# Layer 1 of a four-layer graph network: 128x128 score matmuls against pairs with 128x64 weights

**Trace summary.** The page is one execution under the profiler, slowest core; times in us unless marked ns, Lnnn a source line. Parts: engine busy times, 40 slices in busy tenths (PEclk is TensorE's granted clock), DMA queues, the critical chain, the costliest instruction groups (busy, mean ns, idle before and its releaser), DMA issues.

```text
span 1675.9 us, 49239 instructions
## 1 busy us (share of the span) xinstructions
PE 1456.7 (87%) x21124; PEld 1033.7 (62%) x21124; DVE 1265.2 (75%) x1675; ACT 1053.3 (63%) x1301; POOL 265.6 (16%) x254
## 2 busy tenths in 40 slices
PE   4799948999999999994389988999999988899894
PEld 4444423333333333332389988899989988888893
DVE  6649875676876876875469887889887887788784
ACT  6422216666666666653478777879777876687681
POOL 0005440000000000001102212122212211221111
PEclk6699978999999999996599999999999999999997
DMA  9123000000000000000100111100111101110001
GB/s 232 58 94 121 29 0 1 1 1 1 1 1 0 0 0 1 1 1 1 51 14 17 28 28 28 28 15 17 29 28 28 39 17 28 41 40 15 28 15 26
DMA packets 80090, 46.27 MB, mean 28 GB/s; under 512 B 69276, under 2 KB 69532, under 8 KB 77720
## 3 DMA queue, kind: packets, MB, share of 16 engines
q1 hardware_dynamic: 78984, 42.08, 9.4%
q10 hardware_dynamic: 912, 1.28, 0.3%
HBM read 39.03 MB, written 4.33 MB: 26 GB/s over the span
## 4 chain that ended last, share of the span: by engine, by line
issue 20%; PE 19%; POOL 5%; DVE 4%; ACT 4%; POOLq 0%; DVEq 0%; ACTq 0%
PE banks L1102 11%; PE banks L1106 7%; ACT z L1202 3%; POOL bias L1013 2%; DVE mp L1375 2%; POOL st L1042 1%; PE banks L1112 1%; DVE vf L1302 1%; POOL st L1038 1%; PE banks L1065 0%; POOL tops L1016 0%; ACT uv L1176 0%; PE banks L1077 0%; POOL tt L1031 0%; ACT v L1162 0%
## 5 line engine op out<-in xcount | busy, mean ns | idle before, releaser
L1102 PE MATMUL banks<-v,mp 128*128 128x130 f16 (+1 forms) x8192 | 706.6, 215 | 86.4 <-DVE mn L1383 38.3
L1102 PEld LDWEIGHTS banks<-v,mp 128*128 128x128 bf16 x8192 | 530.7, 98 | 93.5 <-DVE mn L1383 39.6
L1106 PE MATMUL banks<-v,mask_t 128*128 128x65 f16 x6144 | 566.1, 195 | 10.6 <-issue 10.2
L1106 PEld LDWEIGHTS banks<-v,mask_t 128*128 128x128 bf16 x6144 | 485.4, 98 | 15.1 <-issue 14.7
L1202 ACT ACTIVATE z<-si,bias 128x2048 bf16<-128x2048 f32 x240 | 472.4, 1993 | 0.0
L836 DVE TENSOR_TENSOR pm<-e,mask_t 128x1024 f32<-128x1024 f32 x256 | 302.4, 1223 | 127.3 <-ACT e L733 124.3
L733 ACT ACTIVATE e<-banks 128x1024 f32<-128x1024 f32 x256 | 248.6, 1022 | 178.1 <-PE banks L655 177.9
L1375 DVE TENSOR_TENSOR mp<-z,mask_t 128x2048 bf16<-128x2048 bf16 x240 | 292.7, 1222 | 43.2 <-ACT z L1202 25.3
L603 PE MATMUL banks<-pm,xv 128*64 128x512 f32 x1024 | 247.5, 605 | 0.0
L655 PE MATMUL banks<-xa 128*128 128x512 f16 x512 | 196.2, 383 | 1.7 <-ACT xb L706 1.3
L655 PE MATMUL banks<-xb,xa 128*128 128x512 f16 x512 | 195.3, 381 | 0.0
(11 more groups left out here) (174 smaller groups left out, 1711.2 us busy)
## 6 DMA issues: line engine op xcount, KB each, us to landing
si<-s_i_rows SPq DMA_DIRECT2D x16, 1024.0 KB, 5.1
stage<-in_adj SPq DMA_DIRECT2D x12, 1024.0 KB, 5.2
x_rows<-in_x SPq DMA_DIRECT2D x8, 512.0 KB, 5.3
out_x<-x_rows SPq DMA_DIRECT2D x8, 512.0 KB, 4.5
stage<-in_adj SPq DMA_DIRECT2D x4, 768.0 KB, 4.6
a<-in_a ACTq DMA_DIRECT2D x1, 1024.0 KB, 5.7
stage<-in_adj SPq DMA_DIRECT2D x4, 224.0 KB, 4.7
s_i_rows<-h SPq DMA_DIRECT2D x16, 8.0 KB
```

The costliest lines, as they stand in the source:

```text
L1102: nc.tensor.matmul(acc[:, 0:lead.shape[1]], a, lead, start=(jt == 0 and half == 0 and it % 3 == 0), stop=False, skip_group_check=True)
L1106: mm = nc.tensor.matmul(acc[:, W1:2 * W1], m, w[:, 4 + half, :], start=False, stop=False, skip_group_check=True)
```

**Old kernel.**

- median of 3 executions: 1680.6 us
- lowest, highest: 1676.38, 1682.2 us
- span of the profiled execution: 1675.9 us
- PE busy over the span: 1456.7 us (87%)
- DVE, ACT busy over the span: 1265.2 us (75%), 1053.3 us (63%)
- score matmuls (line 655): 1024, mean 383 and 381 ns
- pv matmuls (line 603): 1024 records for 512 instructions, mean 605 ns

**Task.**

```python
def _L1_gnn_ref(input, adj):
    scale = 1.0 / math.sqrt(64)
    scores = jnp.einsum('bnd,bmd->bnm', input, input) * scale
    masked = jnp.where(adj > 0, scores, -1000000000000.0)
    attn = jax.nn.softmax(masked, axis=-1)
    return jnp.einsum('bnm,bmd->bnd', attn, input)

x = _layernorm(x + _L0_gnn_ref(x, L0_gnn_W, L0_gnn_a, adj), axis=-1)
x = _layernorm(x + _L1_gnn_ref(x, adj), axis=-1)
x = _layernorm(x + _L2_gnn_ref(x, adj, L2_gnn_W, L2_gnn_a), axis=-1)
x = _layernorm(x + _L3_gnn_ref(x, adj, L3_gnn_W, L3_gnn_a), axis=-1)
```

**Change tried.** Each score matmul is replaced by two. The first uses 64 columns of the weights and writes partitions 0 to 63 of the bank, the second uses the other 64 and writes partitions 64 to 127; both read the same 512 moving columns. There are then 16 score matmuls in a step in place of 8. Everything else is as before.

```diff
                         for nb in (0, 1):
                             for xm in (xa, xb):
-                                mm = nc.tensor.matmul(S[h][:, 512 * nb:512 * nb + 512],
-                                                      xa[:, par, P * mt:P * mt + P],
-                                                      xm[:, par, 1024 * h + 512 * nb:1024 * h + 512 * nb + 512],
-                                                      start=(xm is xa), stop=(xm is xb))
+                                for part in (0, D):
+                                    mm = nc.tensor.matmul(S[h][part:part + D, 512 * nb:512 * nb + 512],
+                                                          xa[:, par, P * mt + part:P * mt + part + D],
+                                                          xm[:, par, 1024 * h + 512 * nb:1024 * h + 512 * nb + 512],
+                                                          start=(xm is xa), stop=(xm is xb))
                         mm.then_inc(qk_done, 1)
```

**After the run.** Run time went down by 1.0%.

The changed kernel takes 1662.77 us (median of 5 executions, 1659.4 to 1669.95) against 1682.1 us for the kernel before (median of 5, 1676.38 to 1686.3). The ratio is 0.9896, with a 95% interval of 0.9868 to 0.9923, so the gain is 19 us by the medians and 17 us by the ratio (0.0104 x 1682), and between 13 and 22 us by the interval (0.0077 x 1682 and 0.0132 x 1682).

The account below looks back on a forecast made before the run. The prediction took TensorE to bound layer 1; the score stream would cost the same and 72 steps would each save 0.20 us of width changes, 14 us in all, giving 1667 us, range 1652 to 1692.

Parts of the forecast that it names:

- TensorE sets the pace of layer 1: Layer 1: TensorE busy 98.78 of 100 us, VectorE 77.34 and ScalarE 63.61, so both have room for a shorter step.
- pairs of narrow matmuls cost nothing: Layer 1's score matmuls: two 64-column matmuls for different partition halves run together in 0.22 us, one full matmul's pace.
- a plain step gains 0.20 us: Layer 1's borders between scores and pv: width changes go, saving 0.09 us before pv and 0.11 after, of 3.7 us.
- nine of sixteen steps gain and seven do not: Layer 1's 8 batches: seven steps each keep two width changes beside a 128-wide transpose or mean; 72 x 0.20 = 14 us.
- The strongest way to the other side: Layer 1's 1024 score pairs: 0.24 us each costs 20 us, less the 14, so 1687 us; slower by over 0.3%: 0.20.

**Why the prediction was right.**

The forecast was 1667 us from 1680.6, a gain of 14 us, with a range of 1652 to 1692; measured were 1662.77 us and a gain of 19 us by the medians (13 to 22 by the interval of the ratio).

The main cause of the measured outcome is that the changes between 128 and 64 weight columns are gone from most steps of layer 1, where TensorE is busy 98.8% of the time. Before pv and before the scores the next weights were loaded only 0.01 us ahead of the matmul that uses them; with the score matmuls narrow too they are loaded 0.21 and 0.43 us ahead, under the running matmuls. Each of the 8 batches has 16 steps of scores and pv, the product with the values; a plain step, with nothing else in it, went from 3.70 to 3.44 us. With the two banks in the middle of the scores wide again and those next to pv narrow, the changes were back, away from pv: a plain step took 3.67 us and the whole kernel 1694.78 us, beside 1686.45 for the kernel before. With wide and narrow banks in turn, which has two changes more in a plain step, it took 1725.7 us.

- That TensorE sets the pace of layer 1, and VectorE and ScalarE have room for the shorter step: held for most steps, with TensorE busy 98.45 of 100 us after, but not for all. In step 2 of four batches pv now waits for a copy on VectorE (0.30 to 0.42 us more in each, 1.4 in all), and in step 3 of six batches, where the turn of the output waits for ScalarE before and after, the step became 0.13 us longer (0.8 in all).
- That pairs of narrow matmuls cost nothing, read from two pairs at the end of a batch: held over 1024 pairs. The score part of a step took 1.52 us before and 1.51 after. It is so because they run side by side: with all of them on the same half of the partitions the kernel took 1881.55 us, and starts were 0.22 us apart one by one.
- That a plain step gains 0.20 us, 0.09 on entering pv and 0.11 on leaving: this term was sized too low. Leaving was right (0.10 measured in the kernel with banks in turn), but entering costs 0.14: 0.09 up to pv's start, as forecast, and 0.05 us inside pv, whose eight records took 1.94 us after wide matmuls and take 1.89 us after narrow ones. A plain step gained 0.26 us, not 0.20. The forecast compared two pv groups that both followed wide matmuls, so it could not see it.
- That nine of sixteen steps gain and seven do not: held in the sum. By the timelines 66 plain steps went from 244.0 to 228.9 us and seven batch ends from 28.9 to 27.1, a gain of 16.8 us where the forecast had 14.4. At 0.256 us for each, the median gain of a plain step, it would be 18.7; one plain step that was held up by 1.06 us, for a reason that isn't shown, is the larger part of the difference. The 52 steps with a 128-wide transpose or the mean took 228.1 us before and 228.4 after, but that they came out even is partly luck: most of them gained 0.03 to 0.07 us, 1.8 in all, and the waits for VectorE and ScalarE took 2.2 us back.
- The strongest way to the other side was that pairs would need 0.24 us over a long run. They don't: eight pairs took 1.51 us from the first start to the last, 0.22 us each. Only the first pair after a wide matmul took 0.24.

So two errors, the entry into pv sized too low and the waits left out, partly cancel. The layer's 17 us and the medians' 19 us agree within the interval; the stretch behind layer 1 isn't touched by the change, and nothing in the profiles says that it has a share.

The Trainium skill, page "TensorEngine Tiling (Array Packing)", section "Key Properties", says that changing the tiling mode, and not just the tile, drains TensorE. These traces agree, and give the price that the page doesn't: 0.10 us from narrow to wide, 0.12 us from wide to narrow between float16 matmuls and 0.14 us into the float32 pv.

**What to carry to other kernels.**

Where TensorE sets the pace and matmuls with 64 weight columns alternate with wide ones, count the changes of width per step: here one costs about 0.12 us, half a 512-column matmul. Splitting the wide ones into two for the two halves of the partitions cost nothing in TensorE's time here (1.51 us for sixteen, 1.52 for eight), but it pays only if it empties the stretch of changes; one that only moves them gained nothing, and with transposes that stayed wide it lost 8 us. Count the steps in which another engine comes close behind, too: there the shorter step turns into a wait. To see such a cost, look for weight loads that begin only as their own matmul does, and compare starts, inside the next group too.

**What was unexpected in the hardware.**

Matmuls on different column halves need not be neighbours in the program to run side by side. With four float16 matmuls of 512 columns for one half ahead of four for the other, the starts were still in twos and the score part took 1.51 us for sixteen, the same as with the pairs adjacent. If they had started in program order, I had reckoned four to six slots of 0.22 us more in each step. That a narrow matmul takes half a slot is ruled out: with all sixteen on one half the starts came one by one, 0.22 us apart, and the kernel took 1881.55 us.

The Trainium skill, page "TensorE: Matmul & The Clock Gate", section "Part 3: Packing small matmuls — row/col tiling", says that matmuls start and end strictly in program order. These runs differ: besides the score part's 1.51 us, with all scores on the lower half one record of pv started at 501.31 us, ahead of the last score matmul before it in the program, at 501.52, and so in every step with both. The trace shows starts; the ends of matmuls are modelled, so it says nothing of the order in which they end. The measurement decides here. How far ahead one half can run was not tried.
